# Macaron block on one core: head outputs kept on chip, projected and normalised during the attention

## Chip, cores and metric

One core of a Trainium2 chip runs the whole kernel in one launch. The metric is the device time in microseconds (us) of an execution; the time before is the median of three runs.

## What is computed

The input x is (2, 2048, 256). With E = 8 experts that take K = N/E = 512 tokens each, 16 heads of 16, and LN a LayerNorm without weights:

```python
x = x + 0.5 * ffn(LN(x))          # FFN1
x = x + attn(LN(x))
x = x + 0.5 * ffn(LN(x))          # FFN2, the same weights

# ffn: N = 4096 rows
p = softmax(xf @ Ws + bs).T;  vals, routes = top_k(p, 512)
h = gelu(xf[routes] @ W1 + b1);  out = (h @ W2 + b2) * vals
final = zeros.at[routes].add(out)

# attn: causal, rope on q and k
y = softmax(q @ k.T / 4, masked) @ v     # per head
return y.reshape(b, t, 256) @ W_proj + b_proj
```

## The kernel before

macaron runs three phases (ffn, attend, ffn) with a barrier and a clearing of semaphores between two of them. Inside a phase each engine has its own instruction list, written out by hand, with semaphore waits; no scheduler moves anything. X holds all 4096 rows of 256 in SBUF (32 chunks of 128 rows; a block is 4 chunks, 512 rows). The four engines here are TensorE (PE), VectorE (DVE), ScalarE (ACT) and GpSimd (POOL); SyncE (SP) issues most DMAs.

**attend, first part.** Rows are normalised, turned and projected to q, k, v; q and k go rotated to DRAM (qk_dram) and come back as rows of heads (q_rows, k_rows), 4 heads (a group) at a time, in two buffers.

**attend, the attention.** There are NG = 8 groups (2 batches x 4 groups of 4 heads), and per group QB = 4 blocks of 512 queries. Block blk = 4 * group + q. A block q attends to 4 * (q + 1) chunks of 128 keys; each chunk gives two units (a unit is a pair of heads), 80 units per group, 640 in all. Per unit: scores (L1419, PE, two matmuls side by side on 49 rows each) into one of three pairs of PSUM banks; Exp (L1315, ACT, up to 1024 columns) to probs; on the diagonal a mask (L1225, POOL). Per two units: weighted (L1434, PE), four heads at once in tiles of 32 columns, into bank 6 or 7 by the parity of the block. The weights of a head are its 16 columns of v and a column of ones, so that its sum of exponentials comes out beside it. The units of a diagonal chunk are 512, 384, 256 and 128 queries wide; q = 0 has only such ones, and key_chunks mixes them with full ones for q > 0. PE issues two units' scores, then the weighted sum of an earlier pair:

```python
for n in range(len(units)):
    scores(n)                      # waits for Exp of unit n - 3
    if n % 2 == 1 and n >= LEAD:   # LEAD = 5
        weighted(done)
        done += 1
```

When a block's last weighted sum is there, DVE spreads the sums to their heads' lanes (L1548), takes reciprocals of all 512 columns (L1550), multiplies (L1552) into yo, and SP stores the 4 heads to y_dram (L1184), 128 stores in all, behind which the row loads of later groups stand in SP's list.

**ffn.** For FFN2 SP loads y back (L369). PE projects (project, L577: 32 chunks, two matmuls of 128x256 each, every fp32 matmul two records in the trace), DVE adds to X (add, L723) and takes LayerNorm statistics in four quarters (L231 to L250), with a square root on ACT (L257); ACT and, for one block, DVE write normalised rows (L469, L734) to the tile that later holds expert weights; PE turns them (L554), ACT copies the turned blocks (L460), PE makes logits (L564). The logits are turned (L607), and from there the routing (softmax, a search for thresholds, ranks, gathers) and the experts follow. Rows for the gather go to xn_dram (L391), X to the output (L402), to which the experts' results are added. FFN1 does the same without projection.

## Time and profile before

| | us |
|---|---|
| median of 3 runs (lowest, highest) | 1375.96 (1374.4, 1378.04) |
| the profiled execution | 1374.07 |
| its span, first to last instruction | 1372.4 |
| PE busy | 1128.8 (82%) |
| ACT busy | 892.1 (65%) |
| DVE busy | 722.7 (53%) |
| POOL busy | 368.3 (27%) |

Busy shares are means over stages with different limits, so the table tells little about a change in one stage. Ends of matmuls are modelled. An engine's idle time is written in brackets behind an instruction, with what released it.

### The profile page before, as it was taken

What the parts mean: (1) busy time and instruction counts of PE and PEld (TensorE: products, weight loads), DVE (VectorE), ACT (ScalarE), POOL (GpSimd) and SP (SyncE); (2) the same over time, 40 slices, a digit from 0 to 9 for tenths busy, and PEclk for the clock granted to TensorE, in tenths of its full rate; (3) what the DMA queues carried; (4) which work ended last, traced back from release to release, by engine and by line L of the source; (5) the groups of instructions that cost most, each with busy time, mean ns of one, the idle gap of its engine ahead of it and who ended that gap; (6) DMA issues with size and microseconds to landing.
All of it is one profiled execution on the core that took longest, in us unless ns stands there. A gap on an engine that the chain in (4) does not pass through costs nothing. (4 is left out here: it accounts for less than half of the span.)

```text
span 1372.4 us, 20248 instructions
## 1 busy us (share of the span) xinstructions
PE 1128.8 (82%) x7616; PEld 673.1 (49%) x7616; DVE 722.7 (53%) x1350; ACT 892.1 (65%) x1206; POOL 368.3 (27%) x421
## 2 busy tenths in 40 slices
PE   2436999994679759999999999999958525999996
PEld 1225988983345423333333333333317414898895
DVE  5577777752578822344241414233316577777762
ACT  4504456451448669999999999999963411645642
POOL 0004566551100211213121212112100004456652
PEclk9757999997789969999999999999989756999998
DMA  6901355442534978162543526170006711445542
GB/s 232 306 0 59 96 139 126 105 77 61 160 139 170 191 205 188 31 83 37 74 61 50 77 33 88 22 100 15 9 18 215 247 59 31 113 103 139 127 81 24
DMA packets 87916, 140.34 MB, mean 102 GB/s; under 512 B 9224, under 2 KB 63464, under 8 KB 84456
## 3 DMA queue, kind: packets, MB, share of 16 engines
q1 hardware_dynamic: 74824, 119.02, 34.9%
q0 software_dynamic: 12992, 20.00, 8.4%
q8 instruction: 62, 1.02, 0.3%
q14 instruction: 38, 0.31, 0.1%
HBM read 92.52 MB, written 46.40 MB: 101 GB/s over the span
## 5 line engine op out<-in xcount | busy, mean ns | idle before, releaser
L1315 ACT ACTIVATE probs<-psum 128x1024 f32<-128x1024 f32 (+3 forms) x640 | 509.1, 1001 | 11.3 <-PE psum L1419 8.9
L1434 PE MATMUL psum<-probs,v_ones 128*32 128x512 f32 (+3 forms) x2560 | 301.1, 543 | 0.6 <-ACT probs L1315 0.6
L1419 PE MATMUL psum<-q_rows,k_rows 49*128 49x512 f32 (+3 forms) x1280 | 250.9, 447 | 14.0 <-ACT probs L1315 11.1
L1419 PEld LDWEIGHTS psum<-q_rows,k_rows 49*128 49x128 f32 x1280 | 115.2, 185 | 284.5 <-ACT probs L1315 266.2
L1225 POOL TENSOR_SCALAR_AFFINE_SELECT probs<-probs 128x256 f32<-128x256 f32 x256 | 103.3, 410 | 449.3 <-ACT probs L1315 445.8
L427 POOL DMA_INDIRECT xg<-xn_dram,idx x64 | 123.6, 1931 | 343.2 <-DVE idx L838 328.5
L503 ACT ACTIVATE hT<-psum,b1T 128x512 f32<-128x512 f32 x128 | 88.1, 689 | 159.6 <-PE psum L672 159.6
L1548 DVE LOAD_MASK_SELECT den<-psum x32 | 0.4, 14 | 360.3 <-PE psum L1434 337.9
L670 PE MATMUL psum<-weights_upper,hT_upper 128*128 128x256 f32 x512 | 146.9, 287 | 0.0
L672 PE MATMUL psum<-weights_upper,hT_rest 128*128 128x256 f32 x512 | 144.4, 282 | 0.0
L671 PE MATMUL psum<-weights_rest,hT_upper 128*128 128x256 f32 x512 | 144.0, 281 | 0.0
L848 DVE TENSOR_TENSOR hT_rest<-hT,hT_upper 128x512 fp32r<-128x512 f32 x128 | 86.0, 690 | 68.6 <-ACT hT_upper L498 67.5
L670 PE MATMUL psum<-xgT_upper,weights_upper 128*128 128x512 f32 x256 | 102.7, 401 | 6.8 <-DVE xgT_rest L843 6.8
L1550 DVE RECIPROCAL rec<-den 128x512 f32<-128x512 f32 x32 | 107.3, 3353 | 1.1
L672 PE MATMUL psum<-xgT_upper,weights_rest 128*128 128x512 f32 x256 | 102.4, 400 | 0.0
L671 PE MATMUL psum<-xgT_rest,weights_upper 128*128 128x512 f32 x256 | 102.3, 400 | 0.0
L670 PEld LDWEIGHTS psum<-weights_upper,hT_upper 128*128 128x128 f32 x512 | 96.5, 188 | 1.9 <-DVE hT_rest L848 0.4
L671 PEld LDWEIGHTS psum<-weights_rest,hT_upper 128*128 128x128 f32 x512 | 96.4, 188 | 0.1
L672 PEld LDWEIGHTS psum<-weights_upper,hT_rest 128*128 128x128 f32 x512 | 96.4, 188 | 0.0
L1434 PEld LDWEIGHTS psum<-probs,v_ones 128*32 128x32 f32 x2560 | 50.5, 108 | 72.0 <-issue 54.8
L1338 PE MATMUL psum<-xnT,wqk 128*128 128x512 f32 x128 | 64.3, 654 | 18.7 <-ACT qk_biased L1251 18.0
L498 ACT CAST hT_upper<-hT 128x512 fp32r<-128x512 f32 x128 | 76.5, 610 | 0.0
(179 smaller groups left out, 1479.7 us busy)
## 6 DMA issues: line engine op xcount, KB each, us to landing
weights<-in_L_ffn_W_dram SPq DMA_DIRECT2D x32, 1024.0 KB, 6.0
qk_dram<-qk_parts SPq DMA_DIRECT2D x16, 1024.0 KB, 6.4
q_rows<-qk_dram SPq DMA_DIRECT2D x42, 256.0 KB
k_rows<-qk_dram SPq DMA_DIRECT2D x42, 256.0 KB
xn_dram<-weights SPq DMA_DIRECT2D x8, 1024.0 KB, 4.6
X<-in_L_attn_x_dram SPq DMA_DIRECT2D x8, 512.0 KB, 7.6
x_dram<-X SPq DMA_DIRECT2D x1, 4096.0 KB, 17.2
X<-x_dram SPq DMA_DIRECT2D x8, 512.0 KB, 8.3
```

The source lines that it names most:

```text
L427: pool.indirect_dma_start(out=xg[:, e % 2, k, :], out_offset=None, in_=xn_dram, in_offset=bass.IndirectOffsetOnAxis(ap=idx[:, e % NIDX, k: ...
L498: act.copy(h_upper[:, f, :], hT[:, f, :]).then_inc(s["h_hi"], 1)
L503: act.activation(hT[:, f, :], hps[f % 3][:, :], ACT.Gelu_apprx_tanh, bias=b1T[:, e, f:f + 1]).then_inc(s["h_done"], 1)
L670: pe.matmul(out, a[0], b[0], start=first, stop=False)
L671: pe.matmul(out, a[0], b[1], start=False, stop=False)
L672: return pe.matmul(out, a[1], b[0], start=False, stop=last)
L848: dve.tensor_tensor(h_rest[:, f, :], hT[:, f, :], h_upper[:, f, :].bitcast(F32), ALU.subtract).then_inc(s["h_split"], 1)
L1225: pool.affine_select(blk, blk, [[0, 2], [1, P]], ALU.is_ge, 0.0, base=0, channel_multiplier=-1).then_inc(s["masked"], 1)
L1315: act.activation(pr_[:, n % RING_P, :, c0:BLK], src[:, n % RING_S, :, c0:BLK], ACT.Exp, scale=SCALE).then_inc(s["expd"], 1)
L1419: m = pe.matmul(ps[2 * (n % RING_S) + tl][:, c0:BLK], kr[rows, g % 2, pr, kt * P:(kt + 1) * P], qr[rows, g % 2, pr, q * BLK + c0:(q + 1) * ...
L1434: m = pe.matmul(ps[6 + blk % 2][32 * j:32 * j + 32, c0:BLK], va[:, b * TC + kt, (h0 + j) * VW:(h0 + j) * VW + 32], pr_[:, (n + j // 2) % R ...
L1550: dve.reciprocal(rec[:, r, :], den[:, r, :]).then_inc(s["rec_ready"], 1)
```

## The change

The head outputs no longer go to DRAM. DVE turns a block's sums in 32x32 pieces (dve.transpose), so that queries lie on partitions and a head's sum is one column per piece; the reciprocal then has 16 columns instead of 512. Odd groups read v 16 columns earlier, so that their heads land in the other half of each 32-row piece; an even and an odd group share one tile (pairs), which is turned back and is then a full set of 128 weight rows for the projection of two groups. project runs on PE inside the attention, 32 halves (2 chunks each), placed in a host block behind its third and fifth weighted sum, in the bank of 6 and 7 that the host block does not use. DVE adds the halves to X and, for the last pair of groups of a batch, takes statistics (the root by a bit trick and four Newton steps, without ACT) and normalises into room, a tile that now lives through all phases; the even group's q_rows and k_rows lie in it. SP stores normalised rows and X from the attention phase. FFN2 begins with turning; its blocks are copied by ACT (even) and DVE (odd). w_proj and the bias of v are loaded in 8 pieces each, to match the new order of rows; the bias is added to X behind blocks 2 and 3 instead of 5, 6, 7 and 9. The core of the diff:

```diff
-                sp.dma_start(out_dram.rearrange("(c p) d -> p c d", p=P), X[:, :, :]).then_inc(copied, 16)
-
-                sp.wait_ge(s["xn_stored"], START + 16 * PARTS)
+                if x_dram is not None:
+                    sp.dma_start(out_dram.rearrange("(c p) d -> p c d", p=P), X[:, :, :]).then_inc(copied, 16)
+                    sp.wait_ge(s["xn_stored"], START + 16 * PARTS)
+                else:
+                    sp.wait_ge(rows_kept, 2 * 16 * NB)
...
-                normalise(0)
-                for part in range(PARTS):
-                    if part + 1 < PARTS:
-                        normalise(part + 1)
-                    evacuate(2 * part)
-                    evacuate(2 * part + 1)
+                if x_dram is not None:
+                    normalise(0)
+                    for part in range(PARTS):
+                        if part + 1 < PARTS:
+                            normalise(part + 1)
+                        evacuate(2 * part)
+                        evacuate(2 * part + 1)
+                else:
+                    for part in range(PARTS):
+                        evacuate(2 * part)
...
-                def project(part):
...
-                if y_dram is not None:
-                    pe.wait_ge(wp_loaded, START + 16)
-                    project(0)
                 for part in range(PARTS):
-
-                    if y_dram is not None and part + 1 < PARTS:
-                        project(part + 1)
...
-                def add(n):
...
+                    for blk in range(1, NB, 2):
+                        if blk == NB - 1:
+                            bias_columns()
+                        for k in range(KC):
+                            dve.wait_ge(s["xn_turned"], START + KC * blk + k + 1)
+                            dve.wait_ge(s["xT_used"], START + max(blk - 3, 0))
+                            dve.tensor_copy(xT[:, blk % 4, k, :], turns[1][k][:, :]).then_inc(xT_copied[1], 1)
...
+    first_step = [n // 2 for n, (g, q, kt, pr, c0) in enumerate(units) if kt == 0 and pr == 0]
     last_step = [n // 2 for n, (g, q, kt, pr, c0) in enumerate(units) if kt == key_chunks(q)[-1] and pr == 1]
+
+    rounds = [(g, q, half) for g in range(1, NG, 2) for q in range(QB) for half in range(2)]
+    hosts = [min(g * QB + (q + 1 if q < QB - 1 else q + 2), NG * QB) for g, q, half in rounds]
+    hosted = [[n for n, h in enumerate(hosts) if h == blk] for blk in range(NG * QB + 1)]
+    banks = [half if hosts[n] == NG * QB else int(q == 1) for n, (g, q, half) in enumerate(rounds)]
+
+    def users(k, n):
+
+        return max([m + 1 for m in range(n) if banks[m] == k], default=0)
...
-        qr, kr = sb("q_rows", [P, 2, 2, T], F32R), sb("k_rows", [P, 2, 2, T], F32R)
+        qr, kr = ([core.over(n, room, [P, 2, T], F32R, at=i * 2 * T * 4), sb(n, [P, 2, T], F32R)]
+                  for i, n in enumerate(("q_rows", "k_rows")))
...
-        den, rec, yo = (on_work(n, [P, 2, BLK]) for n in ("den", "rec", "yo"))
+        ot, yo = (on_work(n, [P, 2, BLK]) for n in ("o_turned", "yo"))
+        rec, pairs = on_work("rec", [P, 2, BLK // 32]), on_work("pairs", [P, QB, BLK])
...
-                for g in range(NG):
-                    b, h0 = g // GPB, g % GPB * HG
-                    for q in range(QB):
-                        blk = g * QB + q
-                        sp.wait_ge(s["o_read"], START + blk + 1)
-                        for j in range(HG):
-                            sp.dma_start(y_dram[(h0 + j) * HS:(h0 + j + 1) * HS, b * T + q * BLK:b * T + (q + 1) * BLK],
-                                         yo[32 * j:32 * j + HS, blk % 2, :]).then_inc(y_stored[blk % 2], 16)
-                        if q == 0 and g > 0 and g + 1 < NG:
-                            sp.wait_ge(s["scored"], START + g * UNITS)
-                            load_group(sp, g + 1, rows_loaded[(g + 1) % 2])
-                for r in range(2):
-                    sp.wait_ge(y_stored[r], START + 16 * HG * NG * QB // 2)
+                for g in range(2, NG):
+                    sp.wait_ge(s["scored"], START + (g - 1) * UNITS)
+                    load_group(sp, g, rows_loaded[g % 2])
+                for i in range(NB):
+                    sp.wait_ge(s["rows_ready"], START + i + 1)
+                    for dst, src in ((xn_dram, room), (out_dram, X)):
+                        sp.dma_start(dst[i * BLK:(i + 1) * BLK, :].rearrange("(c p) d -> p c d", p=P),
+                                     src[:, i * CPB:(i + 1) * CPB, :]).then_inc(rows_kept, 16)
...
+                        pe.wait_ge(s["added"], START + users(blk % 2, sum(len(m) for m in hosted[:blk])))
...
+                def project(n):
+                    g, q, half = rounds[n]
+                    pe.wait_ge(s["yo_ready"], START + g // 2 * QB + q + 1)
+                    if q == QB - 1 and g + 1 < NG:
+                        pe.wait_ge(s["o_read"], START + (g + 1) * QB + 1)
+                    pe.wait_ge(s["added"], START + users(banks[n], n))
+                    for c in range(2):
+                        at = (2 * half + c) * P
+                        m = pe.matmul(ps[6 + banks[n]][:, c * C:(c + 1) * C], yo[:, q % 2, at:at + P],
+                                      wp[:, g % GPB // 2, :], start=True, stop=True)
+                    m.then_inc(s["projected"], 1)
+
+                def follow(t):
+                    weighted(t)
+                    blk = max(k for k in range(NG * QB) if first_step[k] <= t)
+                    for i, n in enumerate(hosted[blk]):
+                        if t == first_step[blk] + 2 + 2 * i:
+                            project(n)
...
+                for n in hosted[NG * QB]:
+                    project(n)
...
+                def head_outputs(blk):
+                    g, q, r = blk // QB, blk % QB, blk % 2
+                    c = slice(HS * (g % 2), HS * (g % 2) + HS)
+                    dve.wait_ge(s["used"], START + last_step[blk] + 1)
+                    dve.transpose(ot[:, r, :], ps[6 + r][:, :]).then_inc(s["o_read"], 1)
+                    dve.wait_ge(s["o_read"], START + blk + 1)
+                    dve.reciprocal(rec[:, r, :], blocks(ot[:, r, :])[:, :, HS - g % 2]).then_inc(s["rec_ready"], 1)
+                    dve.wait_ge(s["rec_ready"], START + blk + 1)
+                    dve.tensor_tensor(blocks(pairs[:, q, :])[:, :, c], blocks(ot[:, r, :])[:, :, c],
+                                      rec[:, r, :].unsqueeze(2).to_broadcast([P, BLK // 32, HS]), ALU.mult
+                                      ).then_inc(s["scaled"], 1)
+                    dve.wait_ge(s["scaled"], START + blk + 1)
+                    if g % 2 == 1:
+                        dve.transpose(yo[:, r, :], pairs[:, q, :]).then_inc(s["yo_ready"], 1)
+                        dve.wait_ge(s["yo_ready"], START + g // 2 * QB + q + 1)
+
+                def statistics(i):
...
+                    seq.mark(dve.tensor_copy(t3, t2.bitcast(I32)))
+                    seq.step(dve.tensor_scalar(t1, t2, -0.5, None, ALU.mult))
+                    seq.step(dve.tensor_scalar(y.bitcast(I32), t3, -0.5, float(0x5F3759DF), ALU.mult, ALU.add))
+                    for _ in range(4):
+                        seq.step(dve.tensor_tensor(t0, y, y, ALU.mult))
+                        seq.step(dve.tensor_tensor(t0, t0, t1, ALU.mult))
+                        seq.step(dve.scalar_tensor_tensor(y, t0, 1.5, y, ALU.add, ALU.mult))
+
+                def normalise(i):
+                    for c in range(i * CPB, (i + 1) * CPB):
+                        m = dve.tensor_scalar(room[:, c, :], X[:, c, :], mu[:, c:c + 1], rs[:, c:c + 1], ALU.subtract,
+                                              ALU.mult)
+                    m.then_inc(s["rows_ready"], 1)
...
+                def additions(blk):
+                    for n in hosted[blk]:
+                        g, q, half = rounds[n]
+                        c = (g // GPB * QB + q) * CPB + 2 * half
+                        dve.wait_ge(s["projected"], START + n + 1)
+                        x = X[:, c:c + 2, :].rearrange("p c d -> p (c d)")
+                        dve.tensor_tensor(x, x, ps[6 + banks[n]][:, :], ALU.add).then_inc(s["added"], 1)
+                        dve.wait_ge(s["added"], START + n + 1)
+                        if half == 1 and g % GPB == GPB - 1:
+                            statistics(g // GPB * QB + q)
+                            if g == NG - 1:
+                                normalise(g // GPB * QB + q)
+
                 for blk in range(NG * QB):
-                    r = blk % 2
-                    dve.wait_ge(s["used"], START + last_step[blk] + 1)
-                    dve.wait_ge(y_stored[r], START + 16 * HG * (blk // 2))
-                    o = ps[6 + r]
-                    dve.stream_shuffle(den[:, r, :], o[:, :], den_lane).then_inc(s["den_ready"], 1)
-                    dve.wait_ge(s["den_ready"], START + blk + 1)
-                    dve.reciprocal(rec[:, r, :], den[:, r, :]).then_inc(s["rec_ready"], 1)
-                    dve.wait_ge(s["rec_ready"], START + blk + 1)
-                    dve.tensor_tensor(yo[:, r, :], o[:, :], rec[:, r, :], ALU.mult).then_inc(s["o_read"], 1)
-                    if blk in (5, 6, 7, 9):
-                        a, b = QUARTERS[(5, 6, 7, 9).index(blk)]
-                        dve.wait_ge(x_again, START + 16 * PARTS)
-                        dve.tensor_tensor(X[:, a:b, :], X[:, a:b, :],
-                                          bias[:, :].unsqueeze(1).to_broadcast([P, b - a, C]), ALU.add
-                                          ).then_inc(s["biased"], 1)
+                    additions(blk)
+                    head_outputs(blk)
+                    if blk in (2, 3):
+                        for a, b in QUARTERS[2 * (blk - 2):2 * (blk - 1)]:
+                            dve.wait_ge(x_again, START + 16 * PARTS)
+                            dve.tensor_tensor(X[:, a:b, :], X[:, a:b, :],
+                                              bias[:, :].unsqueeze(1).to_broadcast([P, b - a, C]), ALU.add
+                                              ).then_inc(s["biased"], 1)
+                        dve.wait_ge(s["biased"], START + 2 * (blk - 1))
+                    if blk == (NG - 1) * QB:
+                        dve.wait_ge(s["scored"], START + (NG - 1) * UNITS)
+                        for i in range(NB // B * (B - 1)):
+                            normalise(i)
+                additions(NG * QB)
```

**PE in block q = 1 of the second group, before and after.** L1419 / L1406 are scores, L1434 / L1422 the weighted sums.

Before:

```order
L1434 MATMUL psum<-probs_3668,v_ones 32x512 x4
L1419 MATMUL psum<-q_rows,k_rows 128x512 x4
L1434 MATMUL psum<-probs_3668,v_ones 32x512 x4
L1419 MATMUL psum<-q_rows,k_rows 128x256 x4
L1434 MATMUL psum<-probs_3668,v_ones 32x384 x4
L1419 MATMUL psum<-q_rows,k_rows 128x512 x4
L1434 MATMUL psum<-probs_3668,v_ones 32x512 x4
L1419 MATMUL psum<-q_rows,k_rows 128x128 x4
L1434 MATMUL psum<-probs_3668,v_ones 32x256 x4
L1419 MATMUL psum<-q_rows,k_rows 128x512 x4
```

With the change, on the same engine and at the same place:

```order
L1406 MATMUL psum<-q_rows,k_rows 128x512 x4
L1422 MATMUL psum<-probs_3668,v_ones 32x512 x4
L1406 MATMUL psum<-q_rows,k_rows 128x256 x4
L1422 MATMUL psum<-probs_3668,v_ones 32x384 x4
L1436 MATMUL psum<-wproj,yo_3670 128x256 x2
L1406 MATMUL psum<-q_rows,k_rows 128x512 x4
L1422 MATMUL psum<-probs_3668,v_ones 32x512 x4
L1406 MATMUL psum<-q_rows,k_rows 128x128 x4
L1422 MATMUL psum<-probs_3668,v_ones 32x256 x4
L1436 MATMUL psum<-wproj,yo_3670 128x256 x2
L1406 MATMUL psum<-q_rows,k_rows 128x512 x4
```

Two halves of the projection (L1436, two matmuls each) now stand between a weighted sum and the next scores.

**PE at the start of FFN2, before and after.** L577 is the projection, L554 / L546 turns, L564 / L557 logits, L600 / L573 the turning of b1, L607 / L580 that of the logits.

Before:

```order
L577 MATMUL psum<-wproj,hT 128x256 x32
L554 MATMUL psum<-consts,weights 128x128 x16
L577 MATMUL psum<-wproj,hT 128x256 x16
L554 MATMUL psum<-consts,weights 128x128 x16
L564 MATMUL psum<-xnT_ring,ws 32x512 x4
L577 MATMUL psum<-wproj,hT 128x256 x16
L554 MATMUL psum<-consts,weights 128x128 x16
L564 MATMUL psum<-xnT_ring,ws 32x512 x4
L600 MATMUL psum<-consts,b_rows 128x64
L554 MATMUL psum<-consts,weights 128x128 x16
L564 MATMUL psum<-xnT_ring,ws 32x512 x8
L607 MATMUL psum<-consts,logitsT 128x128 x8
```

With the change, on the same engine and at the same place:

```order
L546 MATMUL psum<-consts,room 128x128 x32
L557 MATMUL psum<-xnT_ring,ws 32x512 x4
L546 MATMUL psum<-consts,room 128x128 x16
L557 MATMUL psum<-xnT_ring,ws 32x512 x4
L573 MATMUL psum<-consts,b_rows 128x64
L546 MATMUL psum<-consts,room 128x128 x16
L557 MATMUL psum<-xnT_ring,ws 32x512 x8
L580 MATMUL psum<-consts,logitsT 128x128 x8
```

The projection is gone from between the turns, and the first four blocks are turned at once.

**DVE behind the last block of the attention, before and after.**

Before:

```order
L1548 STREAM_SHUFFLE den_3669<-psum 128x512
L1550 RECIPROCAL rec_3670<-den_3669 128x512
L1552 TENSOR_TENSOR yo_3671<-psum,rec_3670 128x512
L1548 STREAM_SHUFFLE den_3669<-psum 128x512
L1550 RECIPROCAL rec_3670<-den_3669 128x512
L1552 TENSOR_TENSOR yo_3671<-psum,rec_3670 128x512
L1085 UNCONDITIONAL_BRANCH
L149 UNCONDITIONAL_BRANCH
L156 ISA x2
L147 UNCONDITIONAL_BRANCH
L715 UNCONDITIONAL_BRANCH
L723 TENSOR_TENSOR X<-X,psum 128x512
```

With the change, on the same engine and at the same place:

```order
L1557 STREAM_TRANSPOSE o_turned_3669<-psum 128x512
L1559 RECIPROCAL rec_3671<-o_turned_3669 128x16
L1561 TENSOR_TENSOR pairs_3672<-o_turned_3669,rec_3671 128x16x16
L1566 STREAM_TRANSPOSE yo_3670<-pairs_3672 128x512
L1604 TENSOR_TENSOR X<-X,psum 128x512 x2
L1572 BN_STATS bn<-X 128x6 x4
L1577 TENSOR_TENSOR mean<-bn 128x4
L1578 TENSOR_TENSOR ln_tmp<-bn 128x4
```

Before, the phase ends with the product; now 25 more rows follow the four of the division in it (additions, statistics, normalisation of the last block).

## Rows read from the trace of the kernel before

**Rows 1.** Windows by stage; columns: stretch, its length, busy us (instructions) by engine, PEclk, DMA, GB/s.
```profile
core 0: us, PE busy (x) PEld busy (x) DVE busy (x) ACT busy (x) POOL busy (x), PEclk, DMA share, GB/s
...
495.40:1015.98 520.58, 508.25 (x3840) 165.76 (x3840) 158.16 (x129) 509.09 (x640) 103.34 (x256) 0.99 0.42 64
1015.98:1082.38 66.40, 45.55 (x225) 35.42 (x225) 36.50 (x110) 24.88 (x50) 0.15 (x1) 0.85 0.51 166
```

**Rows 2.** Timeline at the end of a train of Exp: start, us, engine, line, operation, count, [idle before].
```profile
567.72 0.73 PE L1419 MATMUL psum<-q_rows,k_rows 49*128 49x512 f32 x4
...
568.26 63.92 ACT L1315 ACTIVATE probs<-psum 128x1024 f32<-128x1024 f32 x80 [0.67 <-PE psum L1419]
...
568.38 0.64 PE L1434 MATMUL psum<-probs,v_ones 128*32 128x256 f32 x8
```

**Rows 3.** Timeline of TensorE and ScalarE in full-width steps.
```profile
716.97 5.30 ACT L1315 ACTIVATE probs<-psum 128x1024 f32<-128x1024 f32 x6
...
717.76 0.91 PE L1419 MATMUL psum<-q_rows,k_rows 49*128 49x512 f32 x4
...
718.60 1.06 PE L1434 MATMUL psum<-probs,v_ones 128*32 128x512 f32 x8
...
719.59 0.85 PE L1419 MATMUL psum<-q_rows,k_rows 49*128 49x384 f32 x4
```

**Rows 4.** Timeline of the seam, from the last weighted sum to the first projection.
```profile
1015.98 0.72 DVE L1548 STREAM_SHUFFLE den<-psum 128x512 f32<-128x512 f32 x1
1016.74 3.35 DVE L1550 RECIPROCAL rec<-den 128x512 f32<-128x512 f32 x1
...
1020.84 1.69 SPq L1184 DMA_DIRECT2D y_dram<-yo  x4
1025.18 0.15 POOL L418 MEMSET ws<- 128x64 f32 x1 [11.86 <-POOLq L147]
...
1026.42 0.39 SPq L365 DMA_DIRECT2D ws<-in_L_ffn_Ws_dram  x1
...
1031.83 12.33 PE L577 MATMUL psum<-wproj,hT 128*128 128x256 f32 x48 [15.92 <-DMA hT<-y_dram]
```

**Rows 5.** Timeline: 32 records of the projection, and their weight loads.
```profile
1050.55 6.78 PEld L577 LDWEIGHTS psum<-wproj,hT 128*128 128x128 f32 x32
...
1050.65 7.07 PE L577 MATMUL psum<-wproj,hT 128*128 128x256 f32 x32
```

**Rows 6.** Timeline of VectorE: statistics, small operations, normalisation.
```profile
340.73 1.41 DVE L231 BATCH_NORM_STATS2 bn<-X 128x6 f32<-128x256 f32 x4 [17.17 <-DMA X<-x_dram]
...
1072.09 0.17 DVE L247 TENSOR_TENSOR ln_tmp<-ln_tmp 128x8 f32<-128x8 f32 x1
1072.29 0.17 DVE L248 TENSOR_TENSOR ln_tmp<-ln_tmp 128x8 f32<-128x8 f32 x1
...
1072.98 1.37 DVE L734 TENSOR_SCALAR weights<-X,mean,rstd 128x256 f32<-128x256 f32 x4
```

**Rows 7.** DMA issues of the page: count, KB each, median us from issue to landing.
```profile
y_dram<-yo SPq DMA_DIRECT2D x128, 32.0 KB, 1.7
...
b<-in_L_ffn_b_dram SPq DMA_DIRECT2D x2, 1024.0 KB, 9.2
```

**Rows 8.** Timeline of TensorE: turns (L554) and logits (L564) in FFN2.
```profile
1058.17 2.02 PE L554 MATMUL psum<-consts,weights 128*128 128x128 f32 x16 [0.44 <-ACT xnT_ring L460]
...
1060.12 1.91 PE L564 MATMUL psum<-xnT_ring,ws 128*32 128x512 f32 x8
...
1076.26 3.60 PE L554 MATMUL psum<-consts,weights 128*128 128x128 f32 x16 [3.34 <-ACT xnT_ring L460]
...
1079.80 2.65 PE L564 MATMUL psum<-xnT_ring,ws 128*32 128x512 f32 x16
```

**Rows 9.** Windows: TensorE's granted clock in two stretches; columns as in rows 1.
```profile
1076.30:1079.70 3.40, 3.40 (x16) 3.19 (x16) 0.00 (x0) 2.54 (x5) 0.00 (x0) 0.50 1.03 333
1079.70:1086.50 6.80, 4.00 (x25) 1.59 (x24) 2.32 (x7) 3.36 (x5) 0.00 (x0) 1.00 1.04 347
```

187 lines of the change are left out of this document (91 added, 96 removed).

## The prediction

> **What bounds the kernel now.** I read the times first: the profiled execution took 1374.07 us (span 1372.4, 1.7 around it); the median of the three runs is 1375.96, 1.9 above it. The sum is made against 1374.07, and 1.9 is added at the end. About 0.3% (4.1 us) is what a measurement of this kernel can tell from no change.
>
> Then the windows by stage [rows 1]. Two stages change: the attention proper, 520.6 us, and the seam from its last weighted sum (1015.98) to the turned logits of FFN2 (1082.38, L607), 66.4 us. FFN1 and the projections of the attention keep their instructions, and behind L607 nothing differs, so what the two stages lose or gain goes into the end one to one.
>
> In the attention ScalarE looks like the limit: 509.1 us of Exp in 520.6 [rows 1], in trains of 80 activations and 63.92 us with one gap of 0.67 between two trains [rows 2]. The question is how far TensorE stands behind it. In a full-width step (two units: their scores, and the weighted sum of an earlier two) it starts scores at 717.76, the weighted sum at 718.60 and the next scores at 719.59: 1.83 us [rows 3]. Where it need not wait for Exp, scores take 0.66 (567.72 to 568.38) [rows 2]; with 0.99 for the weighted sum its own step is 1.66. Its free time is 0.17 per step, not the half that a count of useful work would suggest. The buffer ahead of ScalarE is short too: scores begun at 567.72 release Exp at 568.26, 0.55 later, with ScalarE idle [rows 2]. The scores begun at 717.76 belong to the third Exp of a train from 716.97 at 0.90 each, which starts near 718.8 [rows 3], 1.05 after them. The buffer is 1.05 - 0.55 = 0.5 us. Round the narrow units of a diagonal there is none: the gap of 0.67 is TensorE being late.
>
> The seam [rows 4]: last weighted sum, division (0.72, 3.35 and a product), four stores to y_dram that must land, phase change, POOL's first instruction at 1025.18, loading y back until 1031.83, then 128 records of projection, sums, LayerNorm, turning and logits, TensorE, VectorE and ScalarE taking turns until 1082.38.
>
> **The change, part by part.**
>
> *Projection inside the attention.* One half (project) is two matmuls of 128x256, four records. At 2.4 GHz 32 such records take 7.07 us [rows 5], 0.221 each, so a half is 0.885. A change of tile shape costs something: the weighted sum's eight records of 512 columns, four at a time, would take 4 x 0.221 = 0.885 at that rate, and take 0.99. I put 0.07 on a half for this and its waits: 0.95 us. Bounds: 0.885, and with four weight loads of 0.21 [rows 5] in line 1.7.
> 32 halves are issued, 2 of them behind the last block, 30 in the attention, behind the third and the fifth weighted sum of their host block. Of the 30, 14 lie in blocks q=1 (four odd groups, three even ones), where units are narrow and TensorE is late anyway: I charge all but 0.05 of each, 0.90 x 14 = 12.6. The other 16 come in pairs in q=2 and q=3: the first uses the buffer of 0.5 and stalls ScalarE by 0.45, the two steps to the second give back 2 x 0.17, so that one costs 0.61; 8 pairs x 1.06 = 8.5. Sum **+21**. It is 30 x cost - 7.4: from +19 at 0.885 to +44 at 1.7. Below that, if buffers absorb more than I see, down to +7.
>
> *Division.* Per block, shuffle 0.72, reciprocal of 512 columns 3.35 and product become a 32x32 transpose, a reciprocal of 16 columns (3.35 is 6.5 ns a column; 0.1 and a fixed 0.17 [rows 6] make 0.27), a product of 256 columns (0.4, near the 0.34 of one normalisation [rows 6]) and, in odd groups, a second transpose. No row has a transpose. DVE operations of this shape take from 0.72 to 3.35 [rows 4]; I take 0.73, the shuffle's, which moves the same elements. The page "Vector Engine (DVE) Microarchitecture Reference" of the Trainium skill (section 3.8) calls the transpose pipelined at one element per cycle and lane; by it the sum would stay as it is. The chain is then 0.73 + 0.27 + 0.4 + 0.73 and 0.17 of gaps, 2.3 us. The first half needs its result some 5.2 us behind the block's end (three weighted sums of the next block with their scores at 1.66 to 1.83): hidden, cost nothing; over 5.2 us it is a rival, below. DVE was busy 158 of 520 us [rows 1]. Freeing the bank earlier brings nothing: TensorE's waits there were for Exp.
>
> *Additions and LayerNorm inside.* 30 additions of 0.7, seven blocks of statistics (1.41 for four bn_stats, 3.8 for 22 small operations) and 28 normalisations of 0.34 [rows 6] are DVE work beside ScalarE's: nothing, as long as DVE is in time. It is nearest to late in block 29: 16 normalisations (5.5) behind block 28, then additions, statistics and normalisation (8) in a block of some 14 us; its yo is ready about when block 30 asks for it, so 0 to 2 us. The bias is added behind blocks 2 and 3 instead of 5 to 9: beside the attention as before.
>
> *DMA.* 128 stores of y and 8 loads go, stores of rows come. Nobody waits for SP in the attention but for the row loads, now issued as soon as the group before has been scored, no later than before. At the start of the attention phase SP gets 6 + 7 more issues (bv and w_proj in pieces) in its prologue, where nothing was short of them: nothing, at most 2.
>
> *The seam after.* From 1015.98: 2.3 for the chain; two halves of projection 1.8; 0.25 until DVE sees them and 0.7 for the last addition; bn_stats 1.4; 22 small operations, 17 of them waited for at 0.20 and 5 at 0.085 [rows 6], 3.8; four rows normalised 1.4. Sum 11.7. Two DMA issues of 0.42 [rows 4] and a wait: 12.7. Of the old 9.2, y's landing (1.7 from issue [rows 7]) no longer counts; from its landing, 1023.8, to POOL's first were 1.4. So POOL starts 14.1 behind: the phase change comes **4.9 later**.
> From POOL's first to TensorE's first I take 2.5, between 1.24 (SP's first issue) and 6.65 (TensorE, behind its load) [rows 4]. Then the same turns and logits with nothing between them. Four pairs of blocks: 16 records take 2.02 at 2.4 GHz and 3.60 at 1.2 GHz [rows 8, 9]; one pair cold, three warm, 9.6. Logits 1.91 + 1.91 + 2.65 [rows 8], 6.5; b1 and waits for copies 1.2. Together 17.3. L607 starts 14.1 + 2.5 + 17.3 = 33.9 behind 1015.98, not 66.4: **-32.5**. Cover at risk: b2's load, 9.2 us to landing [rows 7], is needed some 14 us behind the phase change: 0 to 3 us. Expert weights are loaded from the end of the turns, as before.
>
> *Clock of the front.* From 1076.3 to 1079.7 TensorE works at 0.50 of its clock through 16 turns and nothing else, and is at 1.00 for the logits behind them [rows 9]; at 1031.83, after idling, 48 records take 12.33 where 7.07 x 1.5 = 10.6 would do [rows 4, 5], a loss of 1.7 us. So turns raise the clock, and a cold start costs one pair. The Trainium skill, "TensorE: Matmul & The Clock Gate", Part 4, says that a transpose does not count as activity for the gate; by it the front would stay at 1.2 GHz, rival 3.
>
> Sum: -32.5 + 21 = **-11.5** against 1374.07, so 1362.6, and 1364.5 against the median. Own range of this forecast: attention +17 to +29, seam -34 to -27: 1357 to 1374.
>
> **The rivals.**
> 1. *The weight loads of the projection stand in line* (slower). TensorE changes from 32- and 49-row tiles to 128x128 for each half; if its four loads of 0.21 do not hide, a half costs 1.7 and the attention 30 x 1.7 - 7.4 = 43.6: net +11, **1387**. It decides from 1.47 us a half on (36.6 in the attention). Against it: in rows 5 the loads run inside the matmuls. Chance 0.08.
> 2. *The transpose is slow.* At 3.35 each the chain is 7.5 us, over the 5.2 available; twelve host blocks wait 2.3 each (27), the tail grows by 5.3: net +21, 1397. Under 2 us each it costs only the tail. Chance 0.04.
> 3. *The front stays at 1.2 GHz.* Turns 4 x 3.60 in place of 9.6 and logits twice 6.5: +11.3, net 0, 1376. Chance 0.07.
> 4. *TensorE has more room than its steps show*: records may be missing and their ends are modelled. Attention +7: net -25.5, **1350.5**. Chance 0.10. That the seam does not shrink at all is excluded by the order.
>
> **How the numbers follow.** Forecast 0.71; of it 0.65 below 1371.8 and 0.06 within 0.3%. With rival 4, faster has 0.75; same is 0.06 + 0.07 = 0.13; slower 0.12 (rivals 1 and 2). The range takes in rival 4, rival 3 and the upper end of the forecast: 1350 to 1379.
>
> **What would show it.** The profile after should have: no y_dram; the turning of the logits some 34 us behind the last weighted sum; the attention 21 us longer, with ScalarE idle before Exp and the wait put down to scores; groups of 68.5 us (odd) and 66.4 us (even) where 64.6 stood; a projection half near 0.95 us; transposes near 0.73. I am wrong if the attention grows by under 12 or over 29 us, or if TensorE waits there for yo or for the additions.

## The result, and the profile after

The changed kernel takes **1371.19 us** (median of six runs, 1369.37 to 1371.49) beside 1376.15 for the kernel before in the same comparison (1374.40 to 1378.04): ratio 0.996, 95% interval 0.9948 to 0.9971, so 5.0 us or 0.36% faster. The forecast was 11.5 us. The sign is right and the size is not: under half of the gain arrived. The profiled executions are 1374.07 and 1371.33, 2.7 apart, since that of before lies 2.1 below its median. The sums below explain these 2.7 us; where the other 2.1 lie, no trace tells. One execution of the first kernel of experiment 4, 1514.29 us at a granted clock of 0.715, is not counted in its ratio.

The windows by stage of the changed kernel, to be laid beside [rows 1]: from the first Exp to the last division (on VectorE, L1557), from there to the turned logits (L580, once L607), and the rest.

```profile
core 0: us, PE busy (x) PEld busy (x) DVE busy (x) ACT busy (x) POOL busy (x), PEclk, DMA share, GB/s
497.36:1046.44 549.08, 534.74 (x3958) 182.10 (x3956) 128.06 (x353) 512.28 (x640) 110.06 (x256) 0.99 0.40 67
1046.44:1079.13 32.69, 18.60 (x105) 12.47 (x105) 15.02 (x46) 4.98 (x9) 0.15 (x1) 0.79 0.25 77
1079.13:1369.60 290.47, 226.39 (x1542) 201.01 (x1540) 197.47 (x415) 119.87 (x169) 124.23 (x64) 0.86 0.33 86
```

The first Exp of before starts at 496.22, so its attention on the same terms is 519.8. The account is then: ahead of the first Exp +1.1, attention +29.3 (forecast +21), seam 66.4 to 32.7, -33.7 (forecast -32.5), behind it +0.4; together -2.9 of span, where the spans (1372.4 and 1369.6) differ by 2.8. By these sums the attention cost 8.3 more than forecast, and the seam gave 1.2 more.

**The seam** went as summed. Its timeline (start, us, engine, line, operation, [idle before]):

```profile
1046.44 0.72 DVE L1557 STREAM_TRANSPOSE o_turned<-psum 128x512 f32<-128x512 f32 x1 [8.40 <-PE psum L1422]
1047.94 0.71 DVE L1566 STREAM_TRANSPOSE yo<-pairs 128x512 f32<-128x512 f32 x1
1048.71 2.00 PE L1436 MATMUL psum<-wproj,yo 128*128 128x256 f32 x8 [2.33 <-DVE yo L1566]
1050.81 0.69 DVE L1604 TENSOR_TENSOR X<-X,psum 128x512 f32<-128x512 f32 x1 [0.18 <-PE psum L1436]
...
1056.70 1.38 DVE L1594 TENSOR_SCALAR room<-X,mean,rstd 128x256 f32<-128x256 f32 x4
1058.11 0.36 SPq L1176 DMA_DIRECT2D xn_dram<-room  x1
1060.36 0.15 POOL L399 MEMSET ws<- 128x64 f32 x1 [16.57 <-POOLq L146]
1062.53 6.05 PE L546 MATMUL psum<-consts,room 128*128 128x128 f32 x32 [11.82 <-issue]
...
1079.13 1.41 PE L580 MATMUL psum<-consts,logitsT 128*128 128x128 f32 x8
```

POOL's first instruction stands 13.9 behind the last division (forecast 14.1), TensorE's first 16.1 (16.6), L580 32.7 (33.9). The 32x32 transpose takes 0.72, as taken from the shuffle [rows 4]. One part of this was luck. The last two halves ran at full clock here and in experiment 6 (2.00 and 1.99 us); after the same wait of 2.33 us six other kernels of the experiments ran them at 0.54 to 0.58, in 3.4 to 3.7 us, and their turned logits start 34.0 to 34.5 behind the last division. The clock came as argued from [rows 9]. From 1062.53 to 1068.5 TensorE does nothing but turn: 0.50 of its clock at first, 1.00 before the first logits start at 1068.51.

```profile
1062.50:1067.00 4.50, 4.47 (x21) 4.50 (x22) 1.38 (x2) 1.17 (x2) 0.00 (x0) 0.50 0.67 199
1067.50:1068.50 1.00, 1.00 (x10) 0.84 (x8) 0.32 (x1) 0.73 (x2) 0.00 (x0) 1.00 0.05 16
```

So rival 3 is out. By the Trainium skill, "TensorE: Matmul & The Clock Gate", Part 4 (a transpose doesn't count as activity), the second row would stand at 0.50; the trace has 1.00. It records the turns as MATMUL, and does not tell whether they run in the transpose mode that the page means.

**The attention.** Starts of the Exp trains give the groups. Even groups take 66.6 us (forecast 66.4), odd ones 69.3 (forecast 68.5), but the first odd group takes 73.3 (569.71 to 643.02). Before, a group took 64.6. ScalarE's timeline of one ordinary odd group, 709.65 to 778.98:

```profile
709.65 7.99 ACT L1302 ACTIVATE probs<-psum 128x1024 f32<-128x1024 f32 x10 [0.67 <-PE psum L1406]
718.50 2.49 ACT L1302 ACTIVATE probs<-psum 128x1024 f32<-128x1024 f32 x4 [0.85 <-PE psum L1406]
722.16 11.11 ACT L1302 ACTIVATE probs<-psum 128x1024 f32<-128x1024 f32 x12 [1.16 <-PE psum L1406]
733.59 3.35 ACT L1302 ACTIVATE probs<-psum 128x1024 f32<-128x1024 f32 x4 [0.33 <-PE psum L1406]
737.85 16.58 ACT L1302 ACTIVATE probs<-psum 128x1024 f32<-128x1024 f32 x20 [0.92 <-PE psum L1406]
754.77 3.77 ACT L1302 ACTIVATE probs<-psum 128x1024 f32<-128x1024 f32 x4 [0.34 <-PE psum L1406]
759.14 19.17 ACT L1302 ACTIVATE probs<-psum 128x1024 f32<-128x1024 f32 x26 [0.60 <-PE psum L1406]
778.98 6.10 ACT L1302 ACTIVATE probs<-psum 128x1024 f32<-128x1024 f32 x7 [0.67 <-PE psum L1406]
```

There is an idle stretch for every half: 0.85 and 1.16 in q=1, 0.33 and 0.92 in q=2, 0.34 and 0.60 in q=3 (0.67 stood there before [rows 2]). They sum to 4.2; the group is 4.7 longer, and the other 0.5 lies inside the trains (64.46 together beside 63.92 [rows 2]). And the half itself, in TensorE's timeline:

```profile
580.95 1.13 PE L1436 MATMUL psum<-wproj,yo 128*128 128x256 f32 x4
582.01 0.73 PE L1406 MATMUL psum<-q_rows,k_rows 49*128 49x512 f32 x4
```

From its start to the next scores are 1.06 us, not 0.95. The first odd group has something of its own. VectorE, POOL and TensorE at its head, then the windows of the two stretches behind:

```profile
568.17 4.78 DVE L1617 TENSOR_TENSOR X<-X,bias 128x2048 f32<-128x2048 f32 x2
568.41 6.07 POOL L1212 TENSOR_SCALAR_AFFINE_SELECT probs<-probs 128x256 f32<-128x256 f32 x5
...
570.95 0.64 PE L1422 MATMUL psum<-probs,v_ones 128*32 128x256 f32 x8 [1.05 <-POOL probs L1212]
...
573.72 0.65 PE L1422 MATMUL psum<-probs,v_ones 128*32 128x128 f32 x8 [1.46 <-POOL probs L1212]
```
```profile
570.90:574.30 3.40, 1.89 (x20) 0.71 (x20) 2.05 (x1) 2.69 (x3) 3.26 (x4) 0.73 1.03 135
574.30:579.00 4.70, 4.70 (x24) 1.40 (x24) 2.11 (x4) 2.57 (x4) 0.99 (x3) 0.50 1.01 129
```

The additions of the bias behind block 3 run while POOL masks the diagonals of group 1. TensorE waits for masks, twice, and is then at 0.50 of its clock for 4.7 us.

### The profile page after: what moved, and what is told of

The parts are those of the page before. It is cut to its first block and busy times, and to the rows that moved or that the text cites. A ratio compares the mean times of both kernels' runs of the same rounds, so it can differ in the third digit from the quotient of the medians.

```text
span 1369.6 us, 20299 instructions
## 1 busy us (share of the span) xinstructions
PE 1133.3 (83%) x7616; PEld 668.9 (49%) x7616; DVE 670.5 (49%) x1510; ACT 874.0 (64%) x1164; POOL 372.2 (27%) x421
## 3 DMA queue, kind: packets, MB, share of 16 engines
q8 instruction: 62, 1.02, 0.3%
## 5 line engine op out<-in xcount | busy, mean ns | idle before, releaser
L1422 PE MATMUL psum<-probs,v_ones 128*32 128x512 f32 (+3 forms) x2560 | 303.6, 546 | 3.1 <-POOL probs L1212 2.5
L1406 PE MATMUL psum<-q_rows,k_rows 49*128 49x512 f32 (+3 forms) x1280 | 244.0, 442 | 13.6 <-ACT probs L1302 10.6
L1406 PEld LDWEIGHTS psum<-q_rows,k_rows 49*128 49x128 f32 x1280 | 111.4, 186 | 264.8 <-ACT probs L1302 243.0
L1212 POOL TENSOR_SCALAR_AFFINE_SELECT probs<-probs 128x256 f32<-128x256 f32 x256 | 110.1, 436 | 471.8 <-ACT probs L1302 468.8
L411 POOL DMA_INDIRECT xg<-xn_dram,idx x64 | 119.6, 1868 | 309.1 <-DVE idx L815 294.4
L1557 DVE STREAM_TRANSPOSE o_turned<-psum 128x512 f32<-128x512 f32 x32 | 22.9, 716 | 299.9 <-PE psum L1422 299.9
L825 DVE TENSOR_TENSOR hT_rest<-hT,hT_upper 128x512 fp32r<-128x512 f32 x128 | 86.0, 690 | 71.3 <-ACT hT_upper L486 70.1
L1422 PEld LDWEIGHTS psum<-probs,v_ones 128*32 128x32 f32 x2560 | 51.1, 109 | 81.9 <-issue 62.2
L1325 PE MATMUL psum<-xnT,wqk 128*128 128x512 f32 x128 | 65.1, 661 | 18.6 <-ACT qk_biased L1238 18.0
L1604 DVE TENSOR_TENSOR X<-X,psum 128x512 f32<-128x512 f32 x32 | 22.0, 687 | 109.2 <-PE psum L1436 109.2
```

Source lines behind the costliest of these rows:

```text
L411: pool.indirect_dma_start(out=xg[:, e % 2, k, :], out_offset=None, in_=xn_dram, in_offset=bass.IndirectOffsetOnAxis(ap=idx[:, e % NIDX, k: ...
L825: dve.tensor_tensor(h_rest[:, f, :], hT[:, f, :], h_upper[:, f, :].bitcast(F32), ALU.subtract).then_inc(s["h_split"], 1)
L1212: pool.affine_select(blk, blk, [[0, 2], [1, P]], ALU.is_ge, 0.0, base=0, channel_multiplier=-1).then_inc(s["masked"], 1)
L1325: m = pe.matmul(qkp[t % 2][:, :], wqk[:, k, t, :], xT[:, i % 2, k, :], start=(k == 0), stop=(k == KC - 1))
L1406: m = pe.matmul(ps[2 * (n % RING_S) + tl][:, c0:BLK], kr[g % 2][rows, pr, kt * P:(kt + 1) * P], qr[g % 2][rows, pr, q * BLK + c0:(q + 1) * ...
L1422: m = pe.matmul(ps[6 + blk % 2][32 * j:32 * j + 32, c0:BLK], va[:, b * TC + kt, (h0 + j) * VW - HS * (g % 2):(h0 + j) * VW - HS * (g % 2) ...
```

## The experiments

All of them start from the changed kernel; times are medians, and the ratio is to the kernel before with its 95% interval. Some expectations use a **step model**: the scores, weighted sums and Exp of the whole attention in program order, each starting when its engine is free and its input is there, with durations from the trace of before.

**1. The bias elsewhere.**

```diff
-                    if blk in (2, 3):
-                        for a, b in QUARTERS[2 * (blk - 2):2 * (blk - 1)]:
+                    if blk == 2:
+                        for a, b in QUARTERS:
```

> All four additions of the bias stand behind block 2, where the next block begins with full-width units, and none behind block 3, where the next group begins with diagonals. My theory: in the changed kernel the two additions behind block 3 (568.17 to 572.95) slow POOL's masks of group 1 (five masks in 6.07 us, beside 0.41 each elsewhere), TensorE waits 1.46 and 1.05 us for masks and falls to 0.50 of its clock, and group 1 takes 73.3 us where the other odd groups take 69.3. So group 1 falls to 69.3 and the time by 4.0, to 1367.2, with TensorE at 1.00 through group 1. Rival: group 1 is longer for another reason (first use of yo, loads): 1371, and group 1 stays at 73. Second rival: four additions in a row make VectorE late: slower than 1371.

1368.29 (0.9933, 0.9913 to 0.9953). Group 1 takes 69.3 (569.94 to 639.25), the attention of the profiled execution is 3.7 us shorter, and TensorE is at 1.00 through the group. By medians the gain is 2.9. The second test doubles the cause: all four additions behind block 3.

```diff
-                    if blk in (2, 3):
-                        for a, b in QUARTERS[2 * (blk - 2):2 * (blk - 1)]:
+                    if blk == 3:
+                        for a, b in QUARTERS:
```

> All four additions of the bias behind block 3, over 9.4 us of the next group's diagonals instead of 4.7. Theory A: VectorE's addition of 128x2048 slows POOL's masks, and TensorE waits for them and loses its clock: group 1 grows by 3 to 6 us more (76 to 79), and yo of block 4 comes later behind the longer queue of VectorE: 1374 to 1378. Rival: the 4 us of group 1 come from VectorE's being late for the reading of a bank alone: the same sign, but then the masks beside the additions stay at 0.41 each and TensorE's idle time is put down to o_turned or yo, not to probs.

1374.78 (0.9996, 0.9985 to 1.0006), 3.6 over the changed kernel by medians. Group 1 takes 74.4, only 1.1 more than 73.3, so the lower bound of 3 was missed. Of the rest, 1.8 lies in the seam, where the last two halves ran at a clock of 0.55 (3.47 us), and 0.7 in group 0 and ahead of it; neither has to do with the bias. POOL and TensorE at the head of group 1 of this kernel:

```profile
568.11 11.68 POOL L1212 TENSOR_SCALAR_AFFINE_SELECT probs<-probs 128x256 f32<-128x256 f32 x9 [0.30 <-ACT probs L1302]
...
576.45 0.66 PE L1422 MATMUL psum<-probs,v_ones 128*32 128x128 f32 x8 [3.52 <-POOL probs L1212]
```

The second wait for masks has grown from 1.46 to 3.52 (the first is 1.05 as before), while the stretch at half clock behind it is shorter, 3.4 in place of 4.7. It is POOL that TensorE waits for, not o_turned or yo: the mechanism is the first theory's. In the changed kernel the line of masks in 568 to 575 has (minimum, median and maximum in ns):

```profile
L1212 POOL TENSOR_SCALAR_AFFINE_SELECT probs<-probs x6: 401/443/2450, 567.9 to 574.1; 128x256 f32<-128x256 f32 x6
```

Four of the six take 0.40 to 0.48, two take 2.40 and 2.45. These two start while an addition runs and end 0.27 and 0.26 behind its end: 568.41 to 570.81 with an addition until 570.54, 570.76 to 573.21 with one until 572.95. The mask waits until the addition is through. The Trainium skill, "SBUF — State Buffer", section "SBUF: two separate sides", describes such a lock between VectorE with two SBUF inputs and GpSimd, held for a whole instruction; the trace agrees.

**2. The price of a half**: the second of its two matmuls left out inside the attention (30 of 60, so that the second chunk of each half is not projected), and both issued twice.

```diff
-                    for c in range(2):
+                    for c in range(2 if hosts[n] == NG * QB else 1):
```
```diff
-                    for c in range(2):
+                    for c in (0, 1) if hosts[n] == NG * QB else (0, 1, 0, 1):
```

> Of the two matmuls of each half inside the attention the second is left out (30 of 60; the sums of these rows are not the reference's), everything else stays. Theory A, the halves stand in line at some 1.05 us each and little of them is absorbed: half the price goes, 14 x 0.53 in the blocks q=1 and 8 x 1.0 in the pairs of q=2 and q=3, 15.7 us in all: 1355.5, odd groups near 66.8. Theory B, the price is in the change of tile shape and in the waits, not in the columns: the second matmul is nearly free, less than 6 us are gained: above 1365.

> Each half inside the attention issues its two matmuls twice, into the same columns (30 x 2 matmuls more, same result). Theory A: nothing absorbs the second pair, 30 x 0.9 to 1.05 is added: 1398 to 1403, odd groups near 76, even ones near 70.5. Theory B (price in the shape change and its exposed weight load, 0.18 once a half): the slope is the pure 0.885, 1398, not more. Theory C, room left beside the Exp train: less than +20.

Half the work: 1361.38 (0.9871, 0.9842 to 0.9901), its four times lying at 1357.7, 1358.2, 1364.6 and 1365.2; the profiled one is the longest and ran its first group at a clock of 0.56 from 503 to 517, 2.7 us longer than the changed kernel's. Odd groups fall by 2.6 to 66.7 as forecast, even ones by 0.9. The groups behind group 0 fall by 12.4 together. 15.7 had been summed at 0.53 a matmul; at 0.43, the slope below, 30 matmuls are 12.9. The median itself lies between the two forecasts (1355.5, and above 1365) and decides nothing; the groups do, and by them most of the price goes with the matmul. Twice the work: 1398.53 (1.0135, 1.0105 to 1.0164), odd groups 74.5, even ones 68.4, +5.2 for six halves and +1.7 for two, 0.87 each: nothing absorbs it. That is theory B's slope (0.885). The time of 1398.5 fits both theories; theory A's 70.5 for the even groups was 2.1 too high. TensorE's timeline of this kernel, four matmuls where two stood:

```profile
740.68 1.99 PE L1436 MATMUL psum<-wproj,yo 128*128 128x256 f32 x8
742.60 0.73 PE L1406 MATMUL psum<-q_rows,k_rows 49*128 49x512 f32 x4
```

Four take 1.92 to the next scores, two 1.06, and one (in the first of these two kernels, and in the next experiment) 0.63: 0.43 a matmul and **0.20 for each visit**, the change to 128x128 tiles and back. It is read from three sizes. It is as long as one weight load (0.19); whether it is such a load, or something else in the change of shape, was not tried.

**3. The same work in smaller pieces**: one matmul every second or third step, in q=2 and q=3 only.

```diff
-    hosts = [min(g * QB + (q + 1 if q < QB - 1 else q + 2), NG * QB) for g, q, half in rounds]
+    hosts = [g * QB + q + (2 if q < 2 else 4 if g < NG - 1 else 1) for g, q, half in rounds]
...
+    slots = {2: (1, 3, 5, 7), 3: (1, 4, 7, 10)}
...
+                    at = (1, 2, 4, 5, 7, 8, 10, 11) if len(hosted[blk]) > 2 else slots.get(blk % QB, ())
+                    for i, step in enumerate(at):
+                        if t == first_step[blk] + step and hosted[blk]:
+                            project(hosted[blk][i // 2], (i % 2,))
```

> The projection goes one matmul at a time, one in two steps in blocks q=2 and one in three steps in blocks q=3 (four a block, eight in the last block), in place of two at a time in q=1, q=2 and q=3: block q=0 of an odd group is projected in q=2 and q=1 in q=3 of the same group, q=2 and q=3 in the q=2 and q=3 of the next group. Theory A: TensorE's own full-width step is 1.66 and ScalarE's 1.83, so 0.17 a step is free and 0.5 lies ahead in the buffer; a matmul of 0.53 in two steps costs 0.19 and in three nothing. Seven blocks q=2 at 0.26, the last block 1.9, and the bias's 4.0 stays: attention +8 over before in place of +29, 1371 - 21 = 1350. Every group but group 1 near 64.9. Rival B: what TensorE does behind a weighted sum is always in line, however it is spread: 1371. Rival C: each single matmul pays a change of shape of 0.18: 0.71 each, 4 us more than A, 1354.

1370.72 (0.9948, 0.9930 to 0.9967): no gain, and my theory A fell. TensorE and ScalarE of this kernel:

```profile
658.62 0.70 PE L1437 MATMUL psum<-wproj,yo 128*128 128x256 f32 x2
659.25 0.73 PE L1407 MATMUL psum<-q_rows,k_rows 49*128 49x512 f32 x4
```
```profile
672.01 24.84 ACT L1303 ACTIVATE probs<-psum 128x1024 f32<-128x1024 f32 x28 [0.45 <-PE psum L1407]
697.44 9.46 ACT L1303 ACTIVATE probs<-psum 128x1024 f32<-128x1024 f32 x14 [0.59 <-PE psum L1407]
```

Every piece pays the visit (0.63 in place of 0.53, twice as many visits), as rival C has it. Rival B has the time right and not the reason: eight pieces in line would cost 8 x 0.63 = 5.0 a group, and groups 2 to 6 are 2.8 longer than before. ScalarE never stops in the full-width stretch, but at the diagonals behind it (0.45, 0.59): the 0.17 per step is real and was there, yet it is the lead that TensorE needs at the next diagonal. Groups 2 to 6 take 67.4 each, where 68.0 was the mean, and group 1 takes 71.4 in place of 73.3; but the last group, with twelve pieces, takes 74.0 in place of 70.6, and that eats the gain. So the spare time is not where I had looked for it. The place where TensorE waits for ScalarE is this, in the changed kernel's trace:

```profile
587.98 0.43 PE L1422 MATMUL psum<-probs,v_ones 128*32 128x128 f32 x8
588.34 0.50 PE L1406 MATMUL psum<-q_rows,k_rows 49*128 49x512 f32 x2
589.11 0.50 PE L1406 MATMUL psum<-q_rows,k_rows 49*128 49x512 f32 x2 [0.28 <-ACT probs L1302]
```

At the end of a block the weighted sums, which run some three steps behind the scores, are narrow (0.36 to the next start, where a full one takes 0.99), while the scores ahead and their Exp already are the next block's full-width ones. Such a step costs TensorE 1.02 and ScalarE 1.83.

**4. The second half of each host block moved there**, behind the last but one weighted sum; statistics behind the division instead of ahead of it.

```diff
-                        if t == first_step[blk] + 2 + 2 * i:
+                        late = first_step[blk] + 8 if blk == NG * QB - 1 else last_step[blk] - 1
+                        if t == (late if i else first_step[blk] + 2):
```

> Every half keeps its host block; only the second half of a block moves, from behind the fifth weighted sum to behind the last but one (in the very last block behind the ninth). The bias stands behind block 2 as in the run bias_wide (1368.3), and the statistics of a finished block follow the division of the host block instead of preceding it. Theory A: it is the place beside narrow units that counts: two halves within two steps find a buffer of 0.5 us that refills by 0.17 a step only; far apart, and the second one just ahead of the next block's full-width units, each finds it full. A step model of TensorE and ScalarE, fitted to the trace of the kernel before, that gives 69.3 and 66.5 for the groups of the changed kernel (measured 69.3 and 66.6) and 67.6 for the run spread (67.4), gives 66.5 (odd) and 66.0 (even) here: attention -12.8 beside bias_wide: 1355.5. Rival B: the buffer is used up whatever the place: no change, 1368. Rival C: VectorE, with its statistics behind the division, comes late for the next block: some 1360 to 1365, with TensorE waiting for o_turned or the additions.

**1357.02** (0.9871, 0.9849 to 0.9892). Groups 1 to 6 take 66.6 and 66.0 (66.5 and 66.0 expected). The time is 1.5 over theory A's; the last two halves, at a clock of 0.56 (3.42 us in place of 2.00), account for about as much. ScalarE in the same group as above:

```profile
701.59 7.99 ACT L1302 ACTIVATE probs<-psum 128x1024 f32<-128x1024 f32 x10 [0.67 <-PE psum L1406]
710.44 13.78 ACT L1302 ACTIVATE probs<-psum 128x1024 f32<-128x1024 f32 x16 [0.86 <-PE psum L1406]
724.55 19.86 ACT L1302 ACTIVATE probs<-psum 128x1024 f32<-128x1024 f32 x24 [0.33 <-PE psum L1406]
744.74 22.22 ACT L1302 ACTIVATE probs<-psum 128x1024 f32<-128x1024 f32 x28 [0.33 <-PE psum L1406]
767.24 0.66 ACT L1302 ACTIVATE probs<-psum 128x256 f32<-128x256 f32 x2 [0.28 <-PE psum L1406]
```

The idle stretches of the three moved halves (1.16, 0.92, 0.60) are gone, bar 0.28; those of the halves that stayed are as before. Whether the order on VectorE was needed was tried by putting the statistics back ahead of the division:

> As the run late_half, but the statistics of a finished block stand ahead of the division of the host block, as in the changed kernel. It tells whether the gain of late_half is that of the places or needs the new order on VectorE. Theory A, places alone: within 2 us of late_half's 1357.0. Theory B: with the halves late in a block, the 5.3 to 6.7 us of statistics delay the next block's division by as much, and TensorE waits for a bank or for yo in seven blocks (four of group 3 and 4, three of the last group): 2 us each and more, 1365 to 1371.

1370.52 (0.9955, 0.9941 to 0.9968): all of the gain is lost. What TensorE waited for in this kernel's attention (497 to 1045; us in total, times, longest):

```profile
PE psum L1436 <- DVE yo L1567: 9.3, 4, 3.0
```

Statistics take 5.2 us (6.6 with the normalisation). Ahead of the division they make yo late, and a half late in its block leaves no time for it. Group 3, with two waits of 1.7, takes 70.1 in place of 66.6. The last group, to the last division, takes 78.9 in place of 68.8: two waits of 3.0, and a clock of 0.66 and 0.50 in the 5 us behind each. Groups 1, 2, 5 and 6, which have no statistics, take the same as in the run before, so there the places alone give the gain; in groups 3 and 7 the order is needed as well. The order alone was not run, but in the changed kernel group 3 (with statistics) and group 5 (without) both take 69.3, so there it had nothing to give.

**5. Halves in the same four places of every group.** The table of places replaces that of the hosts; two versions differ in the last group.

```diff
+    slots = [(NG * QB, 0)] * len(rounds)
+    for g in range(1, NG, 2):
+        at = ([(g + i, q, s) for i in range(2) for q, s in ((1, 6), (2, 10), (3, 2), (3, 14))] if g < NG - 1 else
+              [(g, q, s) for q, s in ((1, 6), (2, 2), (2, 10), (3, 2), (3, 5), (3, 8))])
...
-                        if t == first_step[blk] + 2 + 2 * i:
+                        if t == first_step[blk] + slots[n][1]:
```

> The same four places in every group, one half each: behind the seventh weighted sum of q=1, the eleventh of q=2, the third and the fifteenth of q=3; the eight halves of an odd group go into this group and the next. The last group takes six halves itself, at 1, 2 and 3 others places. Bias behind block 2, statistics behind the division. Theory A (as in late_half): the step model gives 65.4 for every group from the second odd one on and 69.0 for the last: attention -15.8 beside bias_wide, 1352.5. Rival B: no change against late_half because the first halves there found their buffer already: 1355. Rival C: at 1368, what runs behind a weighted sum is in line wherever it stands.

> As the run placed, but the six halves of the last group stand behind the seventh weighted sum of q=1, the third and eleventh of q=2, and the third, sixth and ninth of q=3. The step model gives 67.7 for the last group in place of 69.0 (attention -1.3). In placed the last division began 1.3 us late, behind the statistics of an earlier block on VectorE; with the last of these halves two steps earlier VectorE is free in time: another -1.3. So 1351.7 beside placed's 1354.2. Rival: the two halves behind the attention ran at half the clock in placed (3.57 us in place of 2.00), and whether they do again depends on what TensorE did before: 1351.7 plus or minus 1.5. Rival: no gain, 1354.

The first gives 1354.24 (0.9840, 0.9826 to 0.9855), the second, whose last group is the one quoted, **1350.92** (0.9816, 0.9801 to 0.9831): 25 us under the kernel before, 20 under the changed one. Its windows by stage:

```profile
494.75:1022.53 527.78, 521.23 (x3958) 179.26 (x3956) 127.92 (x354) 511.68 (x640) 103.93 (x256) 0.99 0.42 67
1022.53:1056.52 33.99, 19.91 (x106) 13.39 (x106) 15.02 (x46) 4.98 (x9) 0.15 (x1) 0.75 0.31 106
```

The attention is 8.0 over before's 519.8 instead of 29.3; the groups between the first and the last take 65.1 and 65.5. The seam is 1.3 longer than in the changed kernel: the last two halves take 3.38 in place of 2.00, at a clock of 0.58 (1024.79 to 1028.20), though TensorE waited the same 2.33 ahead of them. What makes the clock fall there and not in the changed kernel stays open.

**6. The seam as a chain**: eight Newton steps in place of four in the last block's statistics, 12 small operations.

```diff
-                    for _ in range(4):
+                    for _ in range(8 if i == NB - 1 else 4):
```

> The changed kernel with eight instead of four Newton steps in the statistics of the very last block (12 small VectorE operations more, 0.20 each). If the seam after the attention is the chain that my prediction summed (division, two halves, addition, statistics, normalising, stores, phase change), it is longer by 12 x 0.20 = 2.4 us: the turning of the logits starts 35.1 behind the last division instead of 32.7, and the time is 1373.6. Rival: the seam is set by something beside it (the phase change's own work on other engines, SP, POOL): less than 1 us, 1371 to 1372.

1373.30 (0.9984, 0.9972 to 0.9996). From the last division (1044.93) to L580 (1080.5) are 35.6, 2.9 more than 32.7. From the division to the start of the last normalisation are 12.6 in place of 10.3, the 2.4 forecast; the other 0.5 lies behind it, where the first 6 us of turning had a clock of 0.51 in place of 0.59. VectorE's chain is on the path.

## Why the prediction was wrong, point by point

- **The step that failed** is the attention's sum, +21: it put the bias at nothing and the half at 0.95. It measured +29.3. Its terms: 14 halves in q=1 at 0.90 each, 12.6, cost 1.02 each (half of an even group's 2.03), 14.2; eight pairs in q=2 and q=3 at 1.06, 8.5, cost 1.35 (4.72 less 2.03, by two), 10.8; group 0 has 0.3 more; and the **bias, costed at nothing, cost 4.0**.
- *The bias.* "Beside the attention as before" was wrong. I looked at who waits for VectorE, not at who shares something with it. Before, one of the additions (634.51, 2.28) met a mask as well, 1.27 us from 635.78, at a place where nobody waited. Experiment 1 takes the 4.0 away (73.3 to 69.3 in group 1).
- *The half.* 0.95 was 0.885 and 0.07 for the change of tile shape; it is 1.06, with 0.20 for the visit (experiment 2). My formula, 30 x cost - 7.4, gives 24.4 at 1.06, and 25.0 were measured without bias and group 0: the mechanism was right, its input too low.
- *The buffer.* 0.5 us of buffer and 0.17 a step were right for these places, but that they are all that TensorE has was wrong. It has 0.8 in steps at the end of a block, which the changed kernel doesn't use; rival 4 said that there is more room, but not where, and the changed kernel did not find it. The profile of before showed it as the scores' waits for Exp, 11.1 us of TensorE's idle time in the attention, which the prediction names only where it speaks of the bank.
- *Rival 1*, four weight loads in line and 1.7 a half, did not come: a half is 1.06, below the 1.47 from which it decides.
- *Division, additions, LayerNorm inside*: cost nothing, as said; no matmul waited for yo in the attention (a weight load did once, 0.8). The "0 to 2 us" for block 29 did not come. Experiment 4 shows how near it was.
- *Prologue*: "nothing, at most 2": 1.1, of which 0.5 was there at the first load of the attention (337.35 beside 336.88). It tells little: in the ten kernels of the experiments, which have the same prologue, the first Exp starts between 494.75 and 498.98.
- *Seam*: -32.5 forecast, -33.7 measured; experiment 6 confirms the chain. The sum took full clock for the last two halves, which held here and not in most of the experiments. Behind it 0.4 more, not 0.
- The bound "wrong if the attention grows by over 29" was just passed. The forecast's own range does not follow from its parts: +17 to +29 and -34 to -27 give 1359 to 1378 against the median, not 1357 to 1374.

## What to carry to other kernels

Work that is moved under a saturated engine is paid where the feeding engine is late next, not where it is issued: find the steps in which the feeder waits for the saturated engine, and put it there. Here the same 30 halves cost 25 us in one set of places and 8 in another. Before an operation is costed at nothing, ask also what it shares with its neighbours (here VectorE and POOL), and when a stream of small operations is put ahead of a result that others wait for, swap them.

## What the runs showed of the hardware

- A visit of 128x128 tiles between 49- and 32-row work costs 0.20 us on top of 0.43 per matmul of 128x256: 0.63, 1.06 and 1.92 for one, two and four.
- A mask on POOL that starts beside a VectorE addition of 128x2048 with both inputs in SBUF ends 0.26 to 0.27 us behind the addition, whenever it started: 2.45, 2.40 and 1.27 in place of 0.41 us. Additions with one input in PSUM (0.69) did not hold masks up: in the fastest version seven masks ran beside such additions, at 0.41 each.
- TensorE's waits of 1.05 and 1.46 us for masks were followed by 4.7 us at half the clock (574.30 to 579.00); the single wait of 2.33 behind the last division was followed by full clock in the changed kernel and in that of experiment 6, by 0.78 in the first of experiment 1, and by 0.54 to 0.58 in six others.
